# A three-layer kernel for eight images: pads copied within SBUF, later loads queued behind the first image's queries, the memory fill over three images, and a new order of the pieces on every engine

## The chip, the cores and the metric

The kernel runs on one core of one Trainium2 chip. The metric is the time of the device for one execution, in microseconds. Everything stands in one block of five instruction streams: TensorE (PE), VectorE (DVE), ScalarE (ACT), GpSimd (POOL) and SyncE (SP, which only issues transfers here). Each stream runs its own instructions in the order in which they are written, and the streams meet at semaphores.

## The reference

Eight images of 16x16 tokens with 192 channels go through three layers:

```python
# layer A: windowed attention with relative positions, windows of 14x14, 12 heads of 16, then an MLP
xn  = layer_norm(x); win = pad_to_windows(xn)            # padded tokens are zero, so their keys are the bias
attn = softmax(scale * q @ k.T + rel_h + rel_w)          # over the 196 places of a window
x   = x + (attn @ v) @ proj_w + proj_b
x   = x + gelu(layer_norm(x) @ fc1_w + fc1_b) @ fc2_w + fc2_b
# layer B: causal attention over the 256 tokens, 12 heads of 16, on the normalised x, added to x
# layer C: mixture of experts: softmax gate over 8 experts, the best two of each token
gates, idx = top_k(softmax(ln(x) @ gate_w), 2)           # renormalised
x   = x + sum_k gates_k * (gelu(ln(x) @ w1[e_k]) @ w2[e_k])
```

## The kernel before

**Steps.** Images go through a pipeline of steps. `run(step)` calls `step(a, b, c, d)` nine times, for s = 0 to 8: `a` is image s (its norm, its queries and keys of layer A and the relative positions), `b` is image s-1 (attention A and the MLP), `c` is image s-2 (attention B), `d` is image s-3 (gate, routing and the scatter of its rows to the experts' places in memory). A stage whose image does not exist does nothing. `last(c, d, e)` then finishes the last images and runs 39 tiles of 128 rows through the experts, and the tail adds the two experts' results. Every engine has its own `step` and `last`: a list written out by hand of the same pieces, which sets what waits behind what.

**How a piece of layer A reaches PE.** PE computes queries and keys of all heads with channels on the partitions (`q_a`, `k_a`). ACT writes the high part to `staged_a` (`queries_a`, `keys_a`), DVE the low part (`low_queries_a`, `low_keys_a`). SP then moves them between partitions by transfers within SBUF: `queries_in_a` (L396, 8 transfers into `s_q`, for the relative positions), `query_rows_in_a` (L405, 4 transfers into `q_rows_a`) and `keys_in_a` (L414, 4 transfers into `ks_a`); the last two wait until attention A of the image before is done. DVE and ACT also split the relative sums into `q_rows_a` (`split_odd`, `split`, `split_even`, L1281 in the helper). `max_a(0)` (L1924) is the first piece of the next step and waits for all of it, and for `mlp_done` of the image before (DVE `fc2`, L1349). `max_a` writes the raw scores, `reduce_a` on DVE takes their maxima, `row_a` sends these back as one more row of the queries, and `attend_a` computes scores, exponentials (ACT `exp_a`) and sums.

**Layer B** is the same in small: `keys_in_b` (L435) and `queries_in_b` (L428), 4 transfers each; `max_b_of(0)` (L2057) waits for both; `reduce_b`, `row_b`, `attend_b`, `output_b`, `out_b` follow, and `store_t2` (L457) and the norm for the gate hang on `out_b`.

**The pads.** Keys of padded tokens are the key bias. DVE's `pads` builds them once in `staged_pad`; SP writes them to memory (`pad_scratch`, L364) and reads them back into `ks_a` (L370).

**The fill.** `xs_dram`, the sorted rows for the experts, is filled with a blank row first: 32 transfers of 388 KB (`fill`, L387), 16 in step 0 and 16 in step 1. The first `scatter` (step 3) waits for all.

**Loads.** Before the steps SP issues the first image, the weights of layer A, the tables, and then, behind the pads, `mlp_loads` (10 transfers), `route_loads` (3) and `late_loads` (10, layer B and the gate). In step 8 and in `last` come 24 transfers of the experts' weights.

Of the kernel before, what the change touches and what calls it, by code (L numbers as in the profile page):

```python
# [30 lines left out]
TOK = S * S  # L31
# [26 lines left out]
RING = 4  # L58
SCALE_A, SCALE_B = 0.25, 0.0625
# [13 lines left out]
def build(nc, a, out):  # L73

    pad_scratch = nc.dram_tensor("pad_scratch", (2, DC, 2, WIN), F32, kind="Internal").ap()
# [3 lines left out]
    with ExitStack() as keep:  # L79
        ps = [keep.enter_context(nc.psum_tensor(f"ps{u}", [P, 4, 512], F32)) for u in range(2)]  # L80

        def sem(name):

            return keep.enter_context(nc.semaphore(name))

        layers(nc, a, pad_scratch, t2_dram, xs_dram, y_dram, ps, sem, out)


def layers(nc, a, pad_scratch, t2_dram, xs_dram, y_dram, ps, sem, out):
    with ExitStack() as ctx:  # L90
# [166 lines left out]
        def sems(*names):  # L257
# [4 lines left out]
        pad_ready, pad_out, pad_in, ones_set, rows_set, zeros_set, zero_out, fixed, qk_set, went_pad, dve_set = sems(  # L262
            "pad_ready", "pad_out", "pad_in", "ones_set", "rows_set", "zeros_set", "zero_out", "fixed", "qk_set", "went_pad", "dve_set")
# [55 lines left out]
        def by_new_groups(dst, src):  # L319
# [7 lines left out]
                       (k_bias[:, :], a["k_bias"]), (v_bias[:, :], a["v_bias"]))  # L327
# [21 lines left out]
        def _(sp):  # L349
# [18 lines left out]
            for r in (HIGH, LOW):  # L368
                for g in range(2):
                    sp.dma_start(ks_a[r:r + 2 * HD, g:HEADS:2, TOK:KEYS].bitcast(F32),  # L370
                                 pad_scratch[g].rearrange("(h c) s n -> (c s) h n", c=HD)).then_inc(pad_in, 16)
            for dst, src in mlp_loads:
                sp.dma_start(dst, src).then_inc(mlp_in, 16)
            for dst, src in route_loads:
                sp.dma_start(dst, src).then_inc(route_in, 16)
            for dst, src in late_loads:
                sp.dma_start(dst, src).then_inc(late_in, 16)
# [119 lines left out]
            def step(a, b, c, d):  # L497
                for i in b:
                    row_a(i)
                    expert_weights(1)(i)  # L500
                for i in c:
                    keys_in_b(i)
                for i in b:
                    expert_weights(2)(i)
                for i in c:
                    queries_in_b(i)
                for i in a:
                    queries_in_a(i)
                for i in b:
                    expert_weights(4)(i)  # L510
                for i in c:
                    row_b(i)
                for i in b:
                    expert_weights(5)(i)
                for i in a:
                    fill(0)(i)
                    fill(1)(i)
                    fill(2)(i)
                    fill(3)(i)
# [4 lines left out]
                for i in b:  # L524
                    next_x(i)
                    expert_weights(0)(i)
                for i in a:
                    query_rows_in_a(i)
                for i in c:
# [2100 lines left out]
```

## Time and profile before

| | us |
|---|---|
| median of 3 runs | 978.9 (978.24 to 981.94) |
| profiled execution, its own time | 970.29 |
| its span | 968.4 |

The mean clock granted to TensorE over the span is 0.816 of full speed. A step is taken here from the start of `max_a(0)` to the start of the next one. Busy times are of one engine; "idle before" is the time that the engine sat before the row, and the arrow names what ended it. Several terms below are sums over the six inner steps (s = 2 to 7).

### The profile page before, as it was taken

To read this page: it belongs to the slowest core of one execution; us is meant where nothing else is said; L and a number is where in the kernel's file an instruction comes from. 1 tells how busy PE (TensorE), PEld (TensorE's weight loads), DVE (VectorE), ACT (ScalarE), POOL (GpSimd) and SP (SyncE) were. 2 spreads that over 40 slices of the span, in tenths; PEclk is the share of its full clock that TensorE was granted. 3 is DMA by queue.
4 is the path that set the end of the run, shared out by engine and by line. 5 is a ranking of instruction groups with operands and counts; after the bars stand their busy time and mean duration, and the time that the engine had idled before them with its cause. 6 is when DMAs were issued, how large, how long until landed. Compare 5 with 4: busy or idle time off the path is not lost.

```text
span 968.4 us, 15924 instructions
## 1 busy us (share of the span) xinstructions
PE 735.0 (76%) x5772; PEld 639.4 (66%) x5772; DVE 440.1 (45%) x1076; ACT 331.2 (34%) x724; POOL 157.0 (16%) x293
## 2 busy tenths in 40 slices
PE   0507847968996896796797889638868799999990
PEld 0405636856785775685686678526647799989990
DVE  3424524556476356466556647515443522222223
ACT  4102413333352341442344235112416343534430
POOL 5000101110031021121013003001220231111110
PEclk9657878797697697788779769757959899999996
DMA  5990872132122303214213121264650011131116
GB/s 129 209 242 6 208 162 71 30 83 62 39 58 42 100 18 82 75 34 91 66 35 90 41 68 37 55 165 114 190 143 6 26 55 51 42 100 42 42 38 203
DMA packets 73938, 81.11 MB, mean 84 GB/s; under 512 B 11410, under 2 KB 61230, under 8 KB 73862
## 3 DMA queue, kind: packets, MB, share of 16 engines
q1 hardware_dynamic: 70454, 73.08, 30.6%
q0 software_dynamic: 3408, 7.02, 2.0%
q8 instruction: 47, 0.77, 0.3%
q14 instruction: 29, 0.24, 0.1%
HBM read 25.16 MB, written 23.17 MB: 50 GB/s over the span
## 4 chain that ended last, share of the span: by engine, by line
PE 52%; SPq 18%; DMA 13%; DVE 8%; issue 5%; ACT 2%; POOL 1%; another core or an unknown queue 0%; DVEq 0%; POOLq 0%; ACTq 0%
PE ps L2191 7%; PE ps L2174 5%; PE ps L2175 5%; SPq L387 4%; DMA ks_a<-staged_a 4%; DMA qs_b<-staged_b 4%; PE ps L1924 3%; PE ps L2057 3%; PE ps L1963 3%; PE ps L2074 3%; PE ps L1835 3%; PE ps L1948 3%; PE ps L1836 2%; SPq L435 2%; SPq L405 2%
## 5 line engine op out<-in xcount | busy, mean ns | idle before, releaser
L1924 PE MATMUL ps<-ks_a,q_rows_a 128*98 128x196 f32 x192 | 40.8, 351 | 88.0 <-DMA ks_a<-staged_a 50.6
L1372 DVE TENSOR_REDUCE max_b<-ps 128x3 f32<-128x384 f32 x96 | 51.5, 551 | 107.7 <-PE ps L2074 105.6
L1924 PEld LDWEIGHTS ps<-ks_a,q_rows_a 128*98 128x98 f32 x192 | 30.9, 229 | 97.8 <-issue 79.8
L2174 PE MATMUL ps<-rows_t,w_tile 97*128 97x128 f32 x468 | 91.9, 278 | 0.1
L2175 PE MATMUL ps<-rows_t,w_tile 96*128 96x128 f32 x468 | 90.9, 275 | 0.0
L2191 PE MATMUL ps<-w_exp,hid_t 128*128 x468 | 86.4, 336 | 5.4 <-DVE y_out L1540 4.0
L899 ACT ACTIVATE probs_a<-ps 98x392 f32<-98x392 f32 x96 | 47.8, 498 | 120.2 <-PE ps L1951 116.4
L1305 DVE TENSOR_REDUCE max_rows_a<-ps 98x4 f32<-98x784 f32 x48 | 46.7, 973 | 87.3 <-PE ps L1924 86.5
L2191 PEld LDWEIGHTS ps<-w_exp,hid_t 128*128 128x128 f32 x468 | 77.8, 195 | 7.5 <-issue 7.4
L2174 PEld LDWEIGHTS ps<-rows_t,w_tile 97*128 97x128 f32 x468 | 73.3, 193 | 1.0 <-DVE rows_t L1532 0.6
L2057 PE MATMUL ps<-mask_q,ident 128*128 128x256 bf16 x96 | 36.1, 376 | 48.1 <-DMA qs_b<-staged_b 38.7
L2175 PEld LDWEIGHTS ps<-rows_t,w_tile 96*128 96x128 f32 x468 | 71.4, 192 | 0.0
L1523 DVE COPY w_tile<-w_exp 96x768 f32 x39 | 21.7, 558 | 91.9 <-PE ps L2175 84.4
L702 POOL DMA_INDIRECT y_dram<-y_out,tile_x x39 | 37.8, 969 | 146.8 <-DVE y_out L1540 138.1
L1948 PE MATMUL ps<-q_rows_a,ks_a 128*98 128x196 f32 x192 | 51.2, 361 | 6.0 <-DMA q_rows_a<-max_at 3.0
L935 ACT ACTIVATE probs_b<-ps 128x384 f32<-128x384 f32 x96 | 42.1, 488 | 31.2 <-PE ps L2087 27.4
L959 ACT ACTIVATE hid_t<-ps 128x384 f32<-128x384 f32 x78 | 37.2, 484 | 43.7 <-PE ps L2175 43.4
L2057 PEld LDWEIGHTS ps<-mask_q,ident 128*128 128x128 bf16 x96 | 11.6, 121 | 54.0 <-DMA qs_b<-staged_b 39.5
L2074 PE MATMUL ps<-ks_b,qs_b 128*128 128x256 f32 x96 | 44.3, 461 | 0.0
L1951 PEld LDWEIGHTS ps<-q_rows_a,ks_a 128*128 128x128 f32 x192 | 43.1, 276 | 0.0
L1948 PEld LDWEIGHTS ps<-q_rows_a,ks_a 128*98 128x98 f32 x192 | 36.9, 236 | 9.2 <-ACT probs_a L900 4.1
L1951 PE MATMUL ps<-q_rows_a,ks_a 128*128 128x60 f32 x192 | 42.2, 308 | 0.0
(230 smaller groups left out, 1648.2 us busy)
## 6 DMA issues: line engine op xcount, KB each, us to landing
xs_dram<-blank SPq DMA_DIRECT2D x32, 388.0 KB, 9.5
w_exp<-in_e_w SPq DMA_DIRECT2D x16, 576.0 KB
s_q<-staged_a SPq DMA_DIRECT2D x64, 96.0 KB, 3.2
q_rows_a<-staged_a SPq DMA_DIRECT2D x32, 192.0 KB, 3.9
ks_a<-staged_a SPq DMA_DIRECT2D x32, 192.0 KB, 4.4
ks_b<-staged_b SPq DMA_DIRECT2D x32, 192.0 KB, 3.2
qs_b<-staged_b SPq DMA_DIRECT2D x32, 192.0 KB
tile_x<-xs_dram SPq DMA_DIRECT2D x39, 97.0 KB
```

The source lines that it names most:

```text
L899: ac.activation(probs_a[0:HALF, p % 3, e, 0:2 * WIN], BANK_W[0:HALF, e, 0:2 * WIN], ACT.Exp)
L935: ac.activation(probs_b[:, p % 3, e, :], BANK_C[:, e, 0:384], ACT.Exp).then_inc(pr_b, 1)
L1305: dv.tensor_reduce(max_rows_a[0:HALF, 0:2, 2 * p:2 * p + 2].rearrange("p q e -> p e q"), BANK_W[0:HALF, :, 0:2 * WIN].rearrange("p e (q k) ...
L1372: ins = dv.tensor_reduce(max_b3[:, h, :], BANK_C[:, h % 3, 0:384].rearrange("p (a k) -> p a k", a=3), AX.X, ALU.max, negate=True).then_inc ...
L1924: ins = pe.matmul(BANK_W[0:HALF, e, q * WIN:(q + 1) * WIN], qs_a[:, 2 * p + e, q * HALF:(q + 1) * HALF], ks_a[:, 2 * p + e, 0:WIN], start= ...
L1948: pe.matmul(bank[0:HALF, k * WIN:(k + 1) * WIN], ks_a[:, h, k * HALF:(k + 1) * HALF], qs_a[:, h, 0:WIN], start=True, stop=True)
L1951: ins = pe.matmul(bank[:, 2 * WIN + k * OUT:2 * WIN + (k + 1) * OUT], ks_a[:, h, WIN + k * P:WIN + (k + 1) * P], qs_a[:, h, WIN:TOK], star ...
L2057: pe.matmul(bank.rearrange("p (a k) -> p a k", a=2)[:, :, 0:P], ident16[:, :], mask[:, :, :], start=True, stop=False, skip_group_check=True)
L2074: pe.matmul(bank[:, P:3 * P], qs_b[:, h, P:2 * P], ks_b[:, h, 0:2 * P], start=False, stop=True, skip_group_check=True).then_inc(m_ps_b, 1)
L2174: pe.matmul(dst, w1_tile[t % 2][:, 0, cols], rows_t[t % 2][:, 0, :], start=True, stop=False)
L2175: ins = pe.matmul(dst, w1_tile[t % 2][0:DC, 1, cols], rows_t[t % 2][0:DC, 1, :], start=False, stop=True)
L2191: ins = pe.matmul(TILE_Y[:, 0:D], hid_t[t % 2][:, f, :], w_exp[:, bass.ds(e, 1), 2 * MLP + f * D:2 * MLP + (f + 1) * D].rearrange("p e d - ...
```

## The change

The pads no longer go through memory: four transfers copy them from `staged_pad` to `ks_a`, as `keys_in_a` does for real keys (the key bias is loaded in the matching order of partitions). Their issue, and that of the later layers' loads, moves into `step(0)`: routing and MLP loads and the pads ahead of `queries_in_a`, the loads of layer B and of the gate behind `query_rows_in_a`. The 32 fills go over images 0, 1 and 2 (10, 11 and 11), and fewer of them stand ahead of the queries' transfers. Then the pieces of every engine's list are put in a new order. On SP `keys_in_b` now stands ahead of `row_a`, `keys_in_a` right behind `row_b`, and `query_rows_in_a` behind `store_t2`; the experts' weights come behind layer B's transfers. What a piece computes is unchanged.

```diff
@@ SP, loads @@
-            sp.wait_ge(pad_ready, 2)
-            for part in range(2):
-                sp.dma_start(pad_scratch[:, :, part].rearrange("g r n -> r g n"),
-                             staged_pad[:, 4 * part:4 * part + 2, 0:WIN]).then_inc(pad_out, 16)
-            sp.wait_ge(pad_out, 32)
-            sp.wait_ge(rows_set, 1)
...
+            def load_pads(i):
+                if i == 0:
+                    sp.wait_ge(rows_set, 1)
+                    for part in range(2):
+                        sp.wait_ge(pad_ready, part + 1)
+                        for r in (HIGH, LOW):
+                            sp.dma_start(ks_a[r + part:r + 2 * HD:2, :, TOK:KEYS].bitcast(F32),
+                                         staged_pad[:, 4 * part:4 * part + 2, 0:WIN]).then_inc(pad_in, 16)
...
-                    each = FILLS // 8
-                    if i < 2:
-                        for n in range((4 * i + j) * each, (4 * i + j + 1) * each):
+                    if i < FILLED:
+                        part, parts = 4 * i + j, 4 * FILLED
+                        for n in range(FILLS * part // parts, FILLS * (part + 1) // parts):
@@ SP, step @@
+                for i in c:
+                    keys_in_b(i)
                 for i in b:
                     row_a(i)
+                for i in c:
+                    queries_in_b(i)
+                for i in a:
+                    load_route(i)
+                    load_mlp(i)
+                for i in b:
+                    expert_weights(0)(i)
+                for i in a:
+                    load_pads(i)
+                for i in b:
                     expert_weights(1)(i)
-                for i in c:
-                    keys_in_b(i)
+                for i in a:
+                    queries_in_a(i)
+                for i in c:
+                    row_b(i)
+                for i in b:
+                    expert_weights(4)(i)
+                for i in a:
+                    keys_in_a(i)
+                for i in c:
+                    clear_row_b(i)
+                for i in a:
+                    fill(0)(i)
+                for i in b:
+                    expert_weights(5)(i)
+                    expert_weights(3)(i)
+                for i in c:
+                    store_t2(i)
+                for i in a:
+                    query_rows_in_a(i)
+                    fill(1)(i)
+                    load_late(i)
                 for i in b:
                     expert_weights(2)(i)
-                for i in c:
-                    queries_in_b(i)
-                for i in a:
-                    queries_in_a(i)
...
+                    next_x(i)
+                for i in a:
                     fill(2)(i)
                     fill(3)(i)
...
-                for i in a:
-                    query_rows_in_a(i)
+
+            def last(c, d, e):
+                biases(0)
+                expert_weights(7)(B - 1)
                 for i in c:
                     clear_row_b(i)
-                for i in a:
-                    keys_in_a(i)
-
-            def last(c, d, e):
-                expert_weights(7)(B - 1)
-                biases(0)
-                for i in c:
                     queries_in_b(i)
-                expert_weights(6)(B - 1)
-                for i in c:
                     keys_in_b(i)
                 tile_rows(0)
+                expert_weights(6)(B - 1)
@@ POOL, step: seen_now, twins and scatter of d go ahead of query_windows of a @@
+                for i in d:
+                    seen_now(i)
+                for i in a:
                     to_windows(i)
...
                 for i in d:
                     twins(i)
                     scatter(i)
+                for i in a:
+                    query_windows(i)
@@ ACT, step: key_rows_set behind channels_a, tables_high ahead of it @@
                 for i in a:
                     weights_set_a(i)
-                    key_rows_set(i)
...
+                for i in a:
+                    tables_high(i)
...
                     channels_a(i)
...
+                for i in a:
+                    key_rows_set(i)
@@ DVE, step @@
+                for i in a:
+                    pads(i)
                 for i in b:
                     reduce_a(2)(i)
                 for i in a:
                     sums_for_a(i)
-                    pads(i)
+                for i in d:
+                    weigh(i)
...
                     reduce_a(4)(i)
+                for i in c:
+                    low_keys_b(i)
+                for i in b:
                     reduce_a(5)(i)
...
                     out_b(i)
                     sums_for_g(i)
+                    norm_g(i)
                 for i in a:
                     split_even(i)
-                for i in c:
-                    norm_g(i)
                 for i in b:
                     fc2(i)
@@ PE, step @@
+                for i in d:
+                    gate(i)
                 for i in b:
                     max_a(0)(i)
                     max_a(1)(i)
-                for i in d:
-                    gate(i)
...
                     attend_a(0)(i)
                     attend_a(1)(i)
+                    attend_a(2)(i)
+                for i in c:
+                    max_b_of(0)(i)
+                for i in b:
+                    attend_a(3)(i)
...
-                for i in c:
-                    max_b_of(0)(i)
-                    max_b_of(1)(i)
-                for i in b:
-                    attend_a(2)(i)
-                    attend_a(3)(i)
@@ PE, last: q_b, v_b_all, totals, k_b (before: q_b, count, k_b, v_b_all, totals) @@
```

## Rows read from the trace of the kernel before

**Rows 1.** The page: the chain that ended last, shares of the span by engine
```profile
PE 52%; SPq 18%; DMA 13%; DVE 8%; issue 5%; ACT 2%; POOL 1%; another core or an unknown queue 0%; DVEq 0%; POOLq 0%; ACTq 0%
```

**Rows 2.** Stretches: us; busy PE, PEld, DVE, ACT, POOL; clock, DMA share, GB/s
```profile
0.00:75.14 75.14, 15.38 (x65) 10.68 (x65) 23.49 (x42) 15.90 (x20) 15.12 (x34) 0.72 0.84 189
75.14:139.68 64.54, 42.85 (x360) 34.87 (x360) 27.78 (x57) 19.80 (x49) 6.72 (x19) 0.79 0.63 139
139.68:612.78 473.10, 389.57 (x3205) 327.15 (x3206) 267.62 (x658) 169.27 (x413) 77.20 (x166) 0.80 0.25 60
```

**Rows 3.** Timeline of SP's queue, first 75 us: start, length, line, transfer, count
```profile
14.65 0.43 SPq L361 DMA_DIRECT2D probs_a<-in_masks  x1
...
33.73 5.13 SPq L396 DMA_DIRECT2D s_q<-staged_a  x8
38.90 20.97 SPq L387 DMA_DIRECT2D xs_dram<-blank  x16
59.92 3.24 SPq L405 DMA_DIRECT2D q_rows_a<-staged_a  x4
63.21 2.68 SPq L414 DMA_DIRECT2D ks_a<-staged_a  x4
```

**Rows 4.** Timeline of the other engines, first 80 us [idle before, what ended it]
```profile
9.19 4.71 ACT L835 CAST ks_a<-probs_a 64x5424 fp32r<-64x5424 f32 x1 [0.20 <-DMA probs_a<-in_slot_rows]
...
30.29 0.59 ACT L851 ACTIVATE staged_a<-ps 96x512 fp32r<-96x512 f32 x1 [5.99 <-PE ps L1836]
...
42.21 3.54 PE L1878 MATMUL ps<-s_q,rel_w 128*64 128x96 f32 x24 [6.79 <-DMA s_q<-staged_a]
...
49.69 3.78 DVE L1281 TENSOR_TENSOR q_rows_a<-rel_sum,q_rows_a 29x1176 fp32r<-29x1176 f32 x6
```

**Rows 5.** Timeline of the second step: SP, then DVE, then PE
```profile
103.46 20.22 SPq L387 DMA_DIRECT2D xs_dram<-blank  x16
...
127.09 0.56 DVE L1349 TENSOR_TENSOR x<-ps,x_2b 128x384 f32<-128x384 f32 x1 [4.64 <-PE ps L2033]
...
139.68 0.95 PE L1924 MATMUL ps<-ks_a,q_rows_a 128*98 128x196 f32 x4 [12.63 <-DMA ks_a<-staged_a]
```

**Rows 6.** Timeline of one inner step: SP, then DVE
```profile
398.69 2.53 SPq L428 DMA_DIRECT2D qs_b<-staged_b  x4
...
445.57 0.36 SPq L457 DMA_DIRECT2D t_dram<-x  x1
...
446.54 2.54 SPq L405 DMA_DIRECT2D q_rows_a<-staged_a  x4
...
450.03 2.61 SPq L414 DMA_DIRECT2D ks_a<-staged_a  x4
...
449.47 0.55 DVE L1349 TENSOR_TENSOR x<-ps,x_2b 128x384 f32<-128x384 f32 x1
```

**Rows 7.** Busy time in stretches of that inner step
```profile
378.30:387.40 9.10, 8.46 (x36) 7.21 (x37) 7.37 (x23) 0.64 (x2) 0.00 (x0) 0.50 0.00 0
...
400.47:404.89 4.42, 0.01 (x2) 0.01 (x2) 0.00 (x0) 0.70 (x3) 0.00 (x0) 0.57 0.78 170
404.89:418.10 13.21, 13.21 (x144) 11.61 (x145) 6.36 (x15) 4.96 (x15) 1.73 (x6) 0.50 0.21 61
...
450.32:456.80 6.48, 0.00 (x1) 0.03 (x1) 0.61 (x4) 0.64 (x2) 0.90 (x2) 0.65 0.87 155
```

**Rows 8.** Transfers issued in that inner step: count, KB each, median us to landing
```profile
q_rows_a<-staged_a SPq DMA_DIRECT2D x4, 192.0 KB, 3.8
```

**Rows 9.** The chain of waits, first 140 us: start, length, what
```profile
62.56 8.94 DMA q_rows_a<-staged_a
```

**Rows 10.** Timeline of PE, the ninth step and what follows it
```profile
648.95 0.40 PE L2057 MATMUL ps<-mask_q,ident 128*128 128x256 bf16 x1 [13.24 <-DMA qs_b<-staged_b]
...
718.70 0.37 PE L2057 MATMUL ps<-mask_q,ident 128*128 128x256 bf16 x1 [9.43 <-DMA ks_b<-staged_b]
```

**Rows 11.** Busy time in one stretch of the ninth step
```profile
648.95:667.00 18.05, 18.05 (x193) 15.43 (x196) 8.27 (x18) 5.26 (x16) 0.00 (x0) 0.50 0.01 2
```

More of the change, by code:

```diff
@@ L503, in step @@
                 for i in b:
-                    expert_weights(2)(i)
+                    row_a(i)
                 for i in c:
@@ L711, in step @@
                     rstds("a")(i)
+                for i in d:
+                    seen_now(i)
+                for i in a:
                     to_windows(i)
-                    query_windows(i)
-                    blank_rows(i)
-                for i in b:
-                    rstds("m")(i)
-                    add_b2(i)
                 for i in d:
@@ L1548, in step @@
                     reduce_a(0)(i)
-                for i in d:
-                    tables(i)
                 for i in c:
@@ L1638, in last @@
                     weigh(i)
-                    locate(i)
                 for i in c:
                     low_queries_b(i)
-                    low_keys_b(i)
                 for i in d:
+                    locate(i)
                     tables(i)
                 for i in c:
+                    low_keys_b(i)
                     reduce_b(0)(i)
@@ L1648, in last @@
                     reduce_b(2)(i)
-                tile_w1(0)
-                for i in c:
                     reduce_b(3)(i)
@@ L2196, in step @@
             def step(a, b, c, d):
+                for i in d:
+                    gate(i)
                 for i in b:
@@ L2199, in step @@
                     max_a(1)(i)
-                for i in d:
-                    gate(i)
                 for i in c:
@@ L2213, in step @@
                     max_a(4)(i)
-                for i in d:
-                    count(i)
                 for i in a:
@@ L2270, in step @@
                 for i in a:
-                    rel_rows(2)(i)
+                    rel_rows(1)(i)
+                for i in d:
+                    totals(i)
                 for i in c:
@@ L2281, in step @@
                 for i in c:
[L2282 removed]
                     attend_b(3)(i)
+                for i in a:
+                    rel_columns(2)(i)
                 for i in b:
                     transpose_m(i)
[L2286 to L2288 removed]
                 for i in c:
@@ L2291, in step @@
                     attend_b(5)(i)
+                for i in a:
+                    rel_columns(3)(i)
                 for i in b:
@@ L2344, in last @@
                     attend_b(1)(i)
+                tile_fc1(1)(1)
+                for i in c:
+                    attend_b(2)(i)
+                    attend_b(3)(i)
                 tile_transpose(2)
                 for i in c:
-                    attend_b(2)(i)
+                    attend_b(4)(i)
+                tile_fc2(0)
                 tile_transpose(3)
-                for i in c:
-                    attend_b(3)(i)
-                tile_fc1(1)(1)
-                for i in c:
-                    attend_b(4)(i)
                 tile_fc1(0)(2)
-                tile_fc2(0)
                 for i in c:
@@ L2360, in last @@
                     attend_b(6)(i)
+                    output_b(i)
                 tile_fc2(1)
-                for i in c:
-                    output_b(i)
                 tile_fc1(0)(3)
-                tile_fc1(1)(3)
                 for i in c:
                     transpose_g(i)
+                tile_fc1(1)(3)
                 for i in e:
@@ L2370, in last @@
                 tile_fc2(2)
+                for i in e:
+                    count(i)
                 tile_transpose(4)
                 for i in e:
-                    count(i)
+                    totals(i)
                 tile_transpose(5)
-                for i in e:
-                    totals(i)
                 tile_fc1(0)(4)
```

225 lines of the change are left out of this document (106 added, 119 removed).

## The prediction

> **What bounds the kernel now.** I read the chain of waits first, then busy time by stretch, then the timeline around the longest waits of PE. PE has half of the chain, but SP's queue and transfers have 31% [rows 1]: the kernel waits where TensorE has nothing to do. The stretches show where. The first step lasts 75.14 us with PE busy for 15.38, the second 64.54, and the six inner steps 473.10, or 78.85 each, at a granted clock of 0.80 [rows 2].
>
> In the first step SP reaches the queries' transfers only at 33.73, behind 23 loads and the detour of the pads, then spends 20.97 on 16 fills before it can issue the query rows (59.92) and the keys (63.21) [rows 3]. All other work for the next step is over at 49.69 + 3.78 = 53.47 [rows 4]. In the second step the MLP of the first image is done at 127.09 + 0.56 = 127.65, but PE starts at 139.68, because 16 fills of 20.22 stand ahead of the query rows and the keys [rows 5].
>
> An inner step has two holes [rows 6, 7]. At its end the keys are the last transfers in SP's queue (450.03), and PE is idle from 450.32 to 456.80. In the middle, layer B's queries are issued last at 398.69 to 401.22, and PE is idle for 4.42. Behind each hole the granted clock is 0.50, that is 1.2 of 2.4 GHz: for 9.10 us behind the first and for 13.21 behind the second, where PE is busy all the time.
>
> **The change part by part, in microseconds against the profiled execution's 970.3.**
>
> *First step.* SP's prelude ends at 14.65 + 0.43 = 15.08 as before. Now 13 loads follow at 5.13 / 8 = 0.64 each at most [rows 3], until 23.4, then the pads. They wait for `rows_set`, because ScalarE's copy of the key rows moves behind `channels_a`. The copy's 4.71 falls into ScalarE's idle 5.99 ahead of the first queries [rows 4]; without that cover it would cost its 4.71. The queries are written at 30.29 + 0.59 = 30.9. I let SP begin their transfers at 32.5, between 30.9 and 34, as the norm of the image now stands behind `pads` on VectorE, which costs it about 1 us by my estimate. That is 1.2 before the 33.73 of now, so PE's relative rows go from 42.21 to 41.0 and the split ends at 52.3 instead of 53.47. Behind the queries come 5.13 of issue, keys (2.68), two fills (2 x 20.97 / 16 = 2.6) and the query rows (3.24): all issued by 46.1. The last one lands 3.8 after its issue in an inner step [rows 8] and 8.94 in the chain with 16 fills ahead [rows 9]: 49.2 to 54.4. So the first step ends at 52.3 (at most 54.4): **-22.8**, between -20.7 and -24.4. The layer-B loads and the other eight fills (6.4 and 10.5) follow by 63, before SP is needed again.
>
> *Second step.* Three fills (3.8) instead of 16 stand ahead of the query rows, so these are issued 16.4 earlier, at 108.7, and land by 118 even at 8.94. Then the MLP decides: 127.65 and 0.25 that I allow for the release, against 139.68: **-11.8**. The fills that move to the third step follow its query rows in the queue; 8 of them last 8 x 1.3 = 10.4 and end before layer B needs the queue some 10 us into the next step. Without that distance the fourth step would pay up to 10 once.
>
> *The hole at the start of an inner step.* The keys now go out behind `row_b`, in the middle of the step. The last transfers that `max_a(0)` waits for are then the query rows, straight behind `store_t2`: issued from about 445.9 to 448.5 instead of the keys' 450.03 to 452.64 [rows 6]. The last issue starts at 447.9 and lands at 451.7 with 3.8 [rows 8]; PE starts at 452.0 instead of 456.80: **-4.8**. VectorE is the next to be late: `fc2` ends at 450.02 [rows 6], and with `norm_g` now ahead of `split_even` I estimate it within 1 us of that, still before 452.0. `gate` moves into the rest of the hole and costs nothing; without the hole its few matmuls come back.
>
> *The hole in the middle.* `keys_in_b` goes ahead of `row_a`, because `low_keys_b` now stands ahead of the last `reduce_a` and of the routing, so four of the eight transfers are under way when the queries are issued, and PE gets `attend_a(2)` to do meanwhile. The 4.42 goes. What follows, 13.21 at half clock with PE busy throughout, would be 6.6 at full clock; VectorE's 6.36 in that stretch [rows 7] is the floor just below. I take 4.0 of the 6.6 back, as the three engines release one another there and will not all be full; the ends are 0 and 6.6. Together **-8.4**, between -4.4 and -11.0.
>
> What half clock costs here: PE is busy for 8.46 + 13.21 = 21.7 of one inner step at 1.2 GHz, so 10.8 of 78.5 are lost [rows 7]. The Trainium skill's page "TensorE: Matmul & The Clock Gate" (section "What's actually happening") says that for modeling the ramp penalty stays below 1% of a typical kernel's span. By that the clock would give back under 9.7 in the whole kernel instead of the 27 that I take (six times 4.0, and 3 in the ninth step), and the median would come out at 868 or more; the trace does not agree, with its 10.8 in a single step.
>
> *What an inner step pays.* `weigh` and `low_keys_b` now stand ahead of the last `reduce_a`, and so ahead of `row_a` and `attend_a`. VectorE is busy for 7.37 of the 9.10 there, so it has 1.73 to hide them [rows 7]; I charge 1.0, between 0 and 1.73. The scatter's four issues move from the second half of the step into its first third on POOL, ahead of `query_windows`, whose input comes later still: nothing, unless the routing is late. Sum of an inner step: -4.8 - 8.4 + 1.0 = -12.2, six times **-73.2**.
>
> *Ninth step.* Experts' weights no longer stand ahead of layer B's transfers, so the wait of 13.24 goes [rows 10]. Of the 18.05 at half clock behind it [rows 11] up to 9.0 could come back; PE still idles ahead of `attend_a`, so I take 3: **-16.2**, between -13.2 and -22.2.
>
> *After the steps.* Layer B's keys overtake the weights of one expert, but PE computes them behind the values now. Of the 9.43 wait [rows 10] I take **-3**, between 0 and -9.4. The order of the 39 tiles is kept nearly whole; I expect nothing there.
>
> Sum: 22.8 + 11.8 + 73.2 + 16.2 + 3 = 127.0, so 970.3 - 127.0 = 843.3. The median of the runs was 978.9, 1.0089 times the profiled execution's time; by the same factor 843.3 becomes **851**.
>
> **Rivals.**
> 1. *The waits go, the clock stays.* PE keeps half clock in the middle of the steps. For it: PE runs at 0.50 for 13.21 and 18.05 while busy throughout [rows 7, 11], so being busy does not bring the clock back at once. Against it: without the hole it should not drop. The inner step gains 4.8 + 4.4 - 1.0 = 8.2, the ninth 13.2: 22.8 + 11.8 + 49.2 + 13.2 + 3 = 100.0, so 870.3, **878** as a median. The clock page of the Trainium skill named above comes close to this case.
> 2. *The hole at the start stays.* If the query rows need the 8.94 of [rows 9], PE starts at 447.9 + 8.94 = 456.8, as now. For it: transfers share the engines with the scatter and `next_x`. Against it: no 16 fills are ahead. The inner step gains 7.4: 98.2 in all, **880**.
> 3. *More than forecast.* The whole 6.6 in the middle, nothing charged for VectorE, the ninth step and what follows at their ends: 22.8 + 11.8 + 6 x 15.8 + 22.2 + 9.4 = 161, **817**; half way to it, 834.
> 4. *Slower.* The new order spreads PE's work so thin at the start of a step that the clock drops there and stays at 0.50. Each microsecond of PE work that runs at full clock now costs one more. An inner step has 64.9 of PE work [rows 2], about 43 of it at full clock [rows 7]; all of it at half gives 6 x 43 = 258 against the 100 of rival 1: 158 more than now, **1138**. It decides from 100 / 6 = 16.7 per step. For it: clocks come back late. Against it: idle PE is what precedes each drop in these rows, and there is less of it.
>
> **Chances.** The runs spread by 0.4% (978.24 to 981.94), so 0.5% is about what a measurement tells from no change. Forecast (836 to 866) 0.45, rival 3 0.13, rival 1 0.22, rival 2 0.13, rivals 1 and 2 together (3.4 per step, 71 in all, 907) 0.02, slower 0.03, no difference 0.02. Range 826 to 895: it leaves out the far end of rival 3, both holes staying, and the last two. Faster 0.95, same 0.02, slower 0.03.
>
> **What would show it.** Right: `max_a(0)` of the first image near 52, of the second near 105, inner steps of about 66.6; the wait ahead of it ended by the query rows and near 2 us; no wait for layer B's queries in the middle; a granted clock near 1.00 from the middle of a step on; no SP row of 20 us. Wrong: the first `max_a(0)` behind 55 (pads or key rows on the path), inner steps above 70, a clock of 0.50 behind `attend_a`, or a new wait of PE for VectorE at the start of a step.

## The result, and the profile of the changed kernel

| | before | changed |
|---|---|---|
| median of 10 runs each, us | 979.6 (972.7 to 985.9) | 819.0 (813.3 to 832.1) |
| profiled execution: own time, span, us | 970.29, 968.4 | 815.53, 813.7 |
| mean granted clock | 0.816 | 0.922 |

The ratio is 0.836, with a 95% interval of 0.8325 to 0.8395: 160 us less, where the forecast was 127 less in the profiled executions and 128 in the medians. The direction was right; 819 lies below the range of 826 to 895. It is the size that rival 3 gave (817). In the profiled executions the difference is 970.29 - 815.53 = 154.8. A few executions are slower whatever the kernel; the ratios leave them out, and the one profile of old_last is of such an execution, so its steps are not split below.

The page first. PE has 62% of the chain that ended last, and SP's queue, which had 18%, has 4% [rows 1]. The row PEclk is the granted clock, in tenths, in 40 slices of the span.

```profile
PEclk9858999999999999989999995986998999999995
...
PE 62%; DVE 15%; DMA 7%; issue 6%; ACT 4%; SPq 4%; POOL 1%; another core or an unknown queue 0%; DVEq 0%; ACTq 0%; POOLq 0%
```

By stretches (columns as in [rows 2]): the first step, the second, the six inner ones together, the ninth up to the first `gate` of `last`, and what follows.

```profile
0.00:53.44 53.44, 15.70 (x65) 11.04 (x65) 22.68 (x42) 15.89 (x20) 16.68 (x34) 0.83 0.68 152
53.44:104.37 50.93, 41.70 (x359) 33.80 (x360) 27.13 (x54) 19.74 (x49) 5.69 (x17) 0.85 0.80 188
104.37:475.70 371.33, 343.06 (x3214) 284.67 (x3214) 258.17 (x662) 167.06 (x413) 69.76 (x166) 0.97 0.34 91
475.70:537.81 62.11, 54.46 (x466) 45.30 (x466) 34.03 (x91) 22.74 (x56) 9.86 (x19) 0.84 0.51 144
537.81:813.70 275.89, 226.47 (x1672) 216.39 (x1672) 85.52 (x229) 103.19 (x186) 49.07 (x57) 0.91 0.24 74
```

Against [rows 2] the first step is 21.7 shorter, the second 13.6, the six inner steps 101.8, or 17.0 each. Their clock went from 0.80 to 0.97. The ninth step is 62.11 instead of 83.26 (612.78 to the same `gate` at 696.04), 21.2 less. What follows takes 275.89 instead of 272.36.

SP's queue in the first two steps (answers to [rows 3] and [rows 5]). No row is longer than 6.56 us, and the query rows (L412) leave at 42.57 and 88.60 instead of 59.92 and behind 123.68:

```profile
29.34 2.70 SPq L368 DMA_DIRECT2D ks_a<-staged_b  x4
33.56 5.06 SPq L403 DMA_DIRECT2D s_q<-staged_a  x8
38.67 2.58 SPq L421 DMA_DIRECT2D ks_a<-staged_a  x4
41.29 1.24 SPq L394 DMA_DIRECT2D xs_dram<-blank  x2
42.57 3.14 SPq L412 DMA_DIRECT2D q_rows_a<-staged_a  x4
...
88.60 2.53 SPq L412 DMA_DIRECT2D q_rows_a<-staged_a  x4
...
94.77 6.56 SPq L394 DMA_DIRECT2D xs_dram<-blank  x5
```

PE's rows (last item: the idle time before, and what ended it). The first `max_a(0)` starts at 53.44, released by VectorE's split, the second at 104.37, released by the MLP's last addition. In an inner step, that from 226.06, PE comes to `max_b_of(0)` without a wait (L2077), and what it waits for at the end is no transfer but ScalarE's copy for `gate`, 0.82; then `max_a(0)` follows without a wait:

```profile
53.44 0.81 PE L1944 MATMUL ps<-ks_a,q_rows_a 128*98 128x196 f32 x3 [5.83 <-DVE q_rows_a L1298]
```

```profile
104.37 0.58 PE L1944 MATMUL ps<-ks_a,q_rows_a 128*98 128x196 f32 x4 [0.74 <-DVE x L1366]
```

```profile
249.30 0.27 PE L2077 MATMUL ps<-mask_q,ident 128*128 128x256 bf16 x1
...
287.02 0.36 PE L1860 MATMUL ps<-w_gate,xt_g 97*128 97x8 f32 x2 [0.82 <-ACT xt_g L815]
...
287.91 0.31 PE L1944 MATMUL ps<-ks_a,q_rows_a 128*98 128x196 f32 x1
```

The same step in stretches: `max_a(0)` to `row_a`, to the end of `attend_a(1)`, to `row_b`, to the end of `transpose_g`, to the next `max_a(0)`. The clock is 1.00 throughout; compare [rows 7]. It is so in this one of the six inner steps only: in the five others it is 0.50 for 3.4 us near the start, in one of them for 6.8, and that start lasts 16.12 instead of 14.51.

```profile
226.06:240.57 14.51, 12.07 (x74) 8.41 (x73) 13.49 (x39) 4.63 (x9) 3.84 (x14) 1.00 0.12 33
...
246.91:261.01 14.10, 13.57 (x224) 11.66 (x224) 9.83 (x24) 6.50 (x22) 1.72 (x7) 1.00 0.26 75
261.01:286.22 25.21, 23.87 (x198) 20.56 (x198) 17.30 (x43) 13.81 (x31) 2.78 (x5) 1.00 0.28 71
286.22:287.91 1.69, 0.89 (x8) 0.92 (x9) 1.48 (x6) 0.64 (x2) 0.00 (x0) 1.00 0.73 154
```

### The profile page after: what moved, and what is told of

Its sections match the earlier page's. It is cut to its first block, busy times and chain, and to the rows that moved or that the text cites. A ratio compares the mean times of both kernels' runs of the same rounds, so it can differ in the third digit from the quotient of the medians.

```text
span 813.7 us, 15918 instructions
## 1 busy us (share of the span) xinstructions
PE 681.4 (84%) x5772; PEld 591.2 (73%) x5772; DVE 427.5 (53%) x1076; ACT 328.6 (40%) x724; POOL 151.0 (19%) x293
## 4 chain that ended last, share of the span: by engine, by line
PE 62%; DVE 15%; DMA 7%; issue 6%; ACT 4%; SPq 4%; POOL 1%; another core or an unknown queue 0%; DVEq 0%; ACTq 0%; POOLq 0%
PE ps L2211 8%; PE ps L2194 6%; PE ps L2195 6%; PE ps L1855 5%; PE ps L1856 5%; PE ps L2053 4%; PE ps L2026 4%; DVE max_rows_a L1322 3%; PE ps L2077 3%; DVE max_rows_a L1326 3%; PE ps L1968 2%; PE ps L1898 2%; PE ps L2116 2%; DMA y_dram<-y_out,tile_x 2%; PE ps L2107 2%
## 5 line engine op out<-in xcount | busy, mean ns | idle before, releaser
L1389 DVE TENSOR_REDUCE max_b<-ps 128x3 f32<-128x384 f32 x96 | 49.1, 544 | 84.2 <-PE ps L2094 82.3
L1540 DVE COPY w_tile<-w_exp 96x768 f32 x39 | 21.7, 557 | 101.7 <-PE ps L2195 96.4
L1944 PE MATMUL ps<-ks_a,q_rows_a 128*98 128x196 f32 x192 | 34.8, 311 | 18.5 <-DVE max_rows_a L1322 11.3
L1968 PE MATMUL ps<-q_rows_a,ks_a 128*98 128x196 f32 x192 | 41.8, 302 | 7.8 <-ACT probs_a L917 3.3
L1944 PEld LDWEIGHTS ps<-ks_a,q_rows_a 128*98 128x98 f32 x192 | 25.4, 193 | 27.8 <-DVE max_rows_a L1322 19.7
L986 ACT ACTIVATE b_gate<-b,tile_x 128x192 f32 x39 | 17.8, 455 | 64.0 <-DVE y_out L1557 61.4
L968 ACT COPY w_tile<-w_exp 97x768 f32 x39 | 32.3, 832 | 22.6 <-DMA w_exp<-in_e_w 14.3
L1898 PE MATMUL ps<-s_q,rel_w 128*64 128x96 f32 x256 | 29.9, 254 | 9.7 <-DMA s_q<-staged_a 3.5
L1557 DVE SCALAR_TENSOR_TENSOR y_out<-ps,tile_x,b_gate 128x192 f32<-128x192 f32 x39 | 16.3, 418 | 41.3 <-PE ps L2211 37.6
L1291 DVE TENSOR_TENSOR rel_sum<-ps,rel_sum 64x384 f32<-64x384 f32 x32 | 25.1, 811 | 22.2 <-ACT rel_sum L893 13.8
L2107 PE MATMUL ps<-qs_b,ks_b 128*128 128x256 f32 x192 | 36.2, 294 | 0.0
```

The source lines that it names most:

```text
L1389: ins = dv.tensor_reduce(max_b3[:, h, :], BANK_C[:, h % 3, 0:384].rearrange("p (a k) -> p a k", a=3), AX.X, ALU.max, negate=True).then_inc ...
L1898: return pe.matmul(dst, rel_w[:, table, :], toks, start=True, stop=True)
L1944: ins = pe.matmul(BANK_W[0:HALF, e, q * WIN:(q + 1) * WIN], qs_a[:, 2 * p + e, q * HALF:(q + 1) * HALF], ks_a[:, 2 * p + e, 0:WIN], start= ...
L1968: pe.matmul(bank[0:HALF, k * WIN:(k + 1) * WIN], ks_a[:, h, k * HALF:(k + 1) * HALF], qs_a[:, h, 0:WIN], start=True, stop=True)
L2107: ins = pe.matmul(bank[:, k * TOK:TOK + k * P], ks_b[:, h, k * P:(k + 1) * P], qs_b[:, h, k * P:TOK], start=False, stop=True, skip_group_c ...
```

## The experiments

All twelve are measured as ratios to the kernel before on the same chip in the same set of runs (its median there was 982 to 989, so ratios are compared rather than times). The table splits the six inner steps by PE's rows in each profile, in us over all six. "Start" is `max_a(0)` to `row_a`, "middle" `row_a` to `row_b`, "tail" `row_b` to the end of `transpose_g`, "end" from there to the next `max_a(0)`.

| kernel | ratio (95%) | start | middle | tail | end | sum |
|---|---|---|---|---|---|---|
| before | 1 | 92.5 | 186.9 | 155.7 | 38.0 | 473.1 |
| changed | 0.836 (0.8325 to 0.8395) | 87.7 | 124.9 | 148.5 | 10.2 | 371.3 |
| warm_mid | 0.974 (0.966 to 0.983) | 95.4 | 154.8 | 157.0 | 38.3 | 445.4 |
| warm_both | 0.970 (0.961 to 0.979) | 84.0 | 154.8 | 156.2 | 52.1 | 447.2 |
| transfers_only | 0.904 (0.896 to 0.911) | 89.7 | 181.3 | 157.9 | 7.9 | 436.8 |
| orders_only | 0.978 (0.969 to 0.987) | 88.6 | 166.3 | 148.2 | 39.7 | 442.8 |
| keys_late | 0.883 (0.874 to 0.892) | 86.5 | 165.4 | 148.3 | 10.2 | 410.4 |
| keys_late_warm | 0.866 (0.857 to 0.875) | 86.4 | 148.3 | 149.9 | 11.0 | 395.7 |
| attend_late | 0.867 (0.862 to 0.873) | 85.6 | 160.9 | 148.3 | 10.2 | 405.1 |
| tail_pe | 0.854 (0.848 to 0.860) | 87.4 | 134.4 | 158.0 | 10.2 | 390.1 |
| weigh_late | 0.834 (0.827 to 0.842) | 83.2 | 128.1 | 148.4 | 10.2 | 370.0 |
| changed_again | 0.831 (0.827 to 0.835) | 87.2 | 126.3 | 148.4 | 10.2 | 372.1 |
| full_clock | 0.829 (0.824 to 0.833) | 83.3 | 124.0 | 148.6 | 11.4 | 367.3 |
| old_last | 0.835 (0.827 to 0.843) | | | | | |

**The clock by itself: warm_mid and warm_both.** The waits of the kernel before stay; PE gets work in them: `warm(n)` issues n matmuls of `ident` on `ident` into a free part of a PSUM bank, and nobody reads them.

```diff
@@ PE, step of the kernel before; warm(40) in warm_both alone @@
                     attend_a(1)(i)
+                    warm(28)
...
                 for i in c:
                     transpose_g(i)
+                    if i < B - 2:
+                        warm(40)
```

> The kernel before, with 28 dummy matmuls of `ident` on `ident` on PE between `attend_a(1)` and `max_b_of(0)`: about 4.2 us of work that nobody reads, in the wait of 4.42 us for layer B's queries. Theory (a wait of PE costs its own length and then the half clock behind it): the wait stays as long, but the 13.21 us behind it run at full clock and last 6.6 to 8.5, so each of the six inner steps is shorter by 4.7 to 6.6 us, 28 to 40 in all; about 936 to 948 against 976 of the kernel before. Rival (the engines release one another in that stretch, so that the clock is not what sets its length): it stays near 13 and the time within 5 us of the kernel before.

> As warm_mid, and 40 more dummy matmuls (about 6 us) behind `transpose_g`, in the wait at the end of a step. Theory: the start of the next step runs at full clock too; VectorE's maxima set its pace there, so the 15.83 us from `max_a(0)` to `row_a` become about 14.5, as in the changed kernel: 1.3 per step, 8 in all beside warm_mid, 928 to 940. Rival (VectorE sets the start of a step whatever the clock): the same time as warm_mid within 3 us.

`max_b_of(0)` to `row_b` in the step of [rows 7] of the kernel before; then the start of a warm_mid step and the same stretch in it; then the start of a step and the filled end of one of warm_both:

```profile
404.89:424.12 19.23, 19.05 (x225) 16.43 (x225) 10.34 (x24) 6.27 (x19) 1.73 (x6) 0.66 0.15 42
```

```profile
372.58:389.15 16.57, 15.64 (x79) 12.83 (x79) 12.70 (x33) 4.34 (x8) 2.11 (x8) 0.68 0.00 1
...
401.66:414.95 13.29, 13.12 (x227) 11.53 (x224) 9.99 (x24) 5.81 (x19) 1.80 (x6) 1.00 0.25 62
```

```profile
302.55:315.92 13.37, 12.18 (x83) 9.32 (x81) 12.31 (x33) 4.34 (x8) 2.11 (x8) 1.00 0.00 1
...
368.00:376.69 8.69, 8.69 (x81) 8.69 (x80) 0.61 (x4) 0.64 (x2) 0.90 (x2) 1.00 0.66 117
```

In warm_mid `max_b_of(0)` to `row_b` lasts 13.29 at a clock of 1.00; over the six steps of the kernel before it is 123.4, or 20.6 each. So the clock is worth 7.3 per step in the middle. That the other engines got ahead while the dummies ran does not explain it: VectorE has 24 and ScalarE 19 instructions in the stretch in either kernel. The 28 dummies held PE for 6.33 (395.33 to 401.66) instead of 4.2 and ran past the landing, which gave 1.9 of it back; the kernel is 2.6% faster, 25 us, just under the 28 to 40 that the theory asked. In warm_both the start falls from 15.9 to 14.0 per step (95.4 to 84.0 over six; in the kernel before it is 15.4), with VectorE's 33 instructions in it either way. But the 40 dummies last 8.69 where the wait was 6.4, so the two times are not separated (958.7 and 962.5). By the stretches, though not by the times, the clock counts at the start too, against the rival; what is left there is mostly VectorE's (12.31 of 13.37).

**Half of the change each: transfers_only and orders_only.** No diff is needed: SP's part of the change alone, and the four other engines' new orders alone.

> The changed kernel with the old order of pieces on PE, ScalarE, VectorE and GpSimd: only SP's part of the change (pads, loads, fill over three images, SP's order). Theory (the hole at the start of a step goes by SP's order, the hole in the middle needs the other engines' orders): first two steps 34 us less, the six inner steps 4.8 less each, the ninth 13 less, so about 76 in all: near 900. The middle keeps its wait of about 4 us and its half clock, as `keys_in_b` now stands ahead of `row_a` but its second half still waits for `low_keys_b` behind the last `reduce_a`. Rival (SP's order does nearly all): 840 or less.

> The kernel before with the new order of pieces on PE, ScalarE, VectorE and GpSimd; pads, loads, fill and SP's order as before. Theory: no gain in the first two steps, the hole at the start of an inner step stays (6.5 us, by the keys), the hole in the middle goes nearly, as the keys are ready earlier and `attend_a(2)` fills 2.5 us: 8 to 9.5 per inner step, so 48 to 57, near 922. Rival (the new orders need SP's): within 10 us of the kernel before.

transfers_only came out near its theory (893.6 where about 900 was expected), but without the wait of about 4 us that the theory kept in the middle. orders_only missed: 22 us less than the kernel before, where 48 to 57 were expected and the rival had at most 10. Over the six steps the one saves 36.3 and the other 30.3; together they would make 66.6, and the change saves 101.8. What is missing is in the middle. This is PE in the middle of a step of transfers_only (first the rows, then stretches from `max_b_of(0)` on):

```profile
343.48 0.42 PE L1961 MATMUL ps<-q_rows_a,ks_a 128*98 128x196 f32 x2 [1.71 <-DMA q_rows_a<-max_at]
...
347.31 0.39 PE L2070 MATMUL ps<-mask_q,ident 128*128 128x256 bf16 x1 [0.78 <-DMA qs_b<-staged_b]
```

```profile
347.31:350.00 2.69, 2.69 (x14) 2.60 (x14) 1.12 (x2) 0.53 (x2) 0.00 (x0) 0.50 0.00 0
350.00:355.00 5.00, 5.00 (x65) 4.16 (x65) 1.95 (x6) 3.07 (x9) 0.86 (x3) 0.50 0.27 79
355.00:360.00 5.00, 5.00 (x66) 4.34 (x66) 2.81 (x8) 1.31 (x4) 0.86 (x3) 0.50 0.28 82
360.00:365.00 5.00, 5.00 (x23) 4.51 (x22) 2.27 (x5) 1.31 (x4) 0.00 (x0) 0.50 0.01 2
365.00:368.74 3.74, 3.57 (x65) 2.63 (x63) 2.27 (x6) 0.14 (x1) 0.00 (x0) 0.98 0.00 0
```

The 4.42 is nearly gone: 1.71 for `row_a`'s transfer, which now queues behind the keys, and 0.78 for the queries. Yet the clock is at 0.50 for 17.7 us, in which PE is busy all the time: no shorter than the 13.21 behind the old wait. In orders_only the keys and queries still land late (waits of 1.80 to 5.25), and the clock falls in five of the six steps. Not every wait costs the clock: in the first of the six the wait is 1.80 and the stretch behind it runs at 1.00.

```profile
182.00 0.28 PE L2064 MATMUL ps<-mask_q,ident 128*128 128x256 bf16 x1 [1.80 <-DMA qs_b<-staged_b]
```

```profile
182.00:193.74 11.74, 11.40 (x169) 9.77 (x169) 9.84 (x24) 3.66 (x13) 0.86 (x3) 1.00 0.22 61
```

Each half leaves waits in the middle, and in or behind them the clock fell in 11 of 12 steps. Both halves together leave none at `max_b_of(0)`.

**One edit undone in the changed kernel: keys_late, keys_late_warm, attend_late.**

```diff
@@ keys_late: SP, step @@
-                for i in c:
-                    keys_in_b(i)
                 for i in b:
                     row_a(i)
                 for i in c:
+                    keys_in_b(i)
                     queries_in_b(i)
@@ keys_late_warm: the same, and on PE @@
                 for i in c:
+                    warm(16)
                     max_b_of(0)(i)
@@ attend_late: PE, step (SP as changed) @@
                     attend_a(1)(i)
-                    attend_a(2)(i)
                 for i in c:
                     max_b_of(0)(i)
+                    max_b_of(1)(i)
                 for i in b:
+                    attend_a(2)(i)
                     attend_a(3)(i)
                 for i in c:
-                    max_b_of(1)(i)
                     max_b_of(2)(i)
```

> The changed kernel with one edit undone: on SP `keys_in_b` stands behind `row_a` again, ahead of `queries_in_b`. The last query transfer is then issued some 2.6 us later (247.5 instead of 244.9 in the step from 226.06) and lands about 251.2, so PE, which comes to `max_b_of(0)` at 249.30, waits about 2 us in each of the seven steps from the third to the ninth. Theory (a wait of 2 us drops the clock, which stays at half for over 10 us of busy work): each step is longer by the 2 and by 5 to 7 for the clock, 49 to 63 in all; 868 to 882 against 819. Rival (only the wait counts): 2 per step, 833.

> keys_late with 16 dummy matmuls (about 2.4 us, read by nobody) on PE ahead of `max_b_of(0)`, in the wait. Theory: the clock stays, so each step is longer than in the changed kernel by the wait alone, 2.0 to 2.6: 833 to 838, some 40 below keys_late. Rival (the clock is not what costs): no shorter than keys_late.

> The changed kernel with one edit undone on PE: `attend_a(2)` behind `max_b_of(0)` and `max_b_of(1)` again. PE then comes to `max_b_of(0)` 2.4 us earlier, ahead of the landing of the queries (last issue at 244.85 in the step from 226.06, 3.5 to land), and waits some 1.5 us. Theory (early keys and `attend_a(2)` are both needed, since any wait there drops the clock): the stretch from `max_b_of(0)` to `row_b` runs partly at half clock, 3 to 6 us per step, 20 to 40 in all above changed_again. Rival (the early keys alone keep PE busy enough): within 8 us of changed_again.

The wait and the stretch from `max_b_of(0)` to `row_b` of one step: keys_late, then keys_late_warm, then attend_late.

```profile
408.92 0.40 PE L2076 MATMUL ps<-mask_q,ident 128*128 128x256 bf16 x1 [3.69 <-DMA qs_b<-staged_b]
```

```profile
408.92:424.56 15.64, 15.57 (x169) 13.49 (x170) 10.23 (x24) 3.87 (x13) 0.86 (x3) 0.69 0.13 33
```

```profile
400.64:412.34 11.70, 11.36 (x170) 9.73 (x167) 9.83 (x24) 3.65 (x13) 0.86 (x3) 1.00 0.18 53
```

```profile
262.84 0.28 PE L2077 MATMUL ps<-mask_q,ident 128*128 128x256 bf16 x1 [1.36 <-DMA qs_b<-staged_b]
```

```profile
262.84:270.00 7.16, 7.16 (x77) 6.38 (x78) 3.53 (x8) 3.60 (x10) 0.85 (x3) 0.54 0.20 56
270.00:275.00 5.00, 5.00 (x66) 4.15 (x64) 1.89 (x5) 1.31 (x4) 0.86 (x3) 0.50 0.28 80
275.00:279.00 4.00, 4.00 (x27) 3.81 (x26) 3.58 (x9) 1.20 (x4) 0.00 (x0) 0.74 0.02 3
279.00:282.16 3.16, 3.10 (x61) 2.17 (x59) 1.60 (x5) 0.03 (x1) 0.00 (x0) 1.00 0.00 0
```

keys_late came out at the lower edge of its theory (867.5 by its median, where 868 to 882 was expected and the rival had 833), but the parts differ: the waits are 1.75 to 5.42, 3.5 on the mean, and the stretch behind them is 3.3 per step longer than in the changed kernel, not 5 to 7. Behind the wait of 1.75, in the first of the six steps, the clock did not fall. With dummies in the wait the stretch is back at 11.7 at full clock. The time falls by 17 us instead of some 40 and misses the 833 to 838 that the theory gave, as there was less for the clock to give and PE, held by dummies or by what was left of the wait, still comes late to `max_b_of(0)`. attend_late is the sharpest: a wait of 1.36 and then half clock to about 277, with PE busy throughout. Its six waits sum to 8.5, its middle is 34.6 longer than that of changed_again: 1.4 per step for the wait and, by difference, 4.4 for the clock. The kernel is 36.3 slower than changed_again, where the theory gave 20 to 40 and the rival at most 8. So early keys alone do not suffice.

**The start, the tail and what follows: weigh_late, tail_pe, old_last.**

```diff
@@ weigh_late: VectorE, step @@
-                for i in d:
-                    weigh(i)
                 for i in b:
                     reduce_a(3)(i)
...
                     low_queries_b(i)
+                for i in d:
+                    weigh(i)
                 for i in c:
                     reduce_b(0)(i)
@@ tail_pe: PE, step, old order from row_b to fc1(0): rel_rows(0), rel_rows(1), output_a, rel_rows(2), attend_b(0), ... @@
@@ old_last: the function last of all five engines as in the kernel before @@
```

> The changed kernel with `weigh` on VectorE behind `low_queries_b` instead of ahead of `reduce_a(3)`. Theory (VectorE sets the start of a step, busy for 13.49 of the 14.51 us there): the five instructions of `weigh` take about 0.8 us, so each of the six inner steps is shorter by 0.7 and `max_a(0)` to `row_a` lasts 13.7; 4 to 6 in all, near 814. Rival (PE sets it, or the time is given back behind it): within 2 us of the changed kernel.

> The changed kernel with the old order on PE between `row_b` and `fc1(0)` (relative rows and columns, `output_a`, layer B's scores). Theory (the 1.2 us that `row_b` to the end of `transpose_g` lost per step come from this order on PE): the stretch lasts 25.5 to 26.2 again instead of 24.7, 6 to 8 in all above changed_again. Rival (they come from the orders on ScalarE and VectorE): 24.7 stays and the time is within 3 us.

> The changed kernel with the old order behind the steps (the function `last`) on all five engines. Theory: the new order there gains nothing, since `tile_transpose(0)` now stands ahead of `max_b_of(0)` on PE and waits 9.77 us for the scattered rows where the old order waited 9.43 us for the keys; from the first gate of `last` to the end the old one takes 272.4 to 277 us, the new one 275.9. So 0 to 4 less than the changed kernel: 815 to 819. Rival (the new order gains the 3 us of the prediction and something else took it back): 3 or more above the changed kernel, 822 or more.

The start of a step of weigh_late, then the tail of a step of tail_pe:

```profile
230.63:244.40 13.77, 11.69 (x73) 8.51 (x73) 12.86 (x34) 4.63 (x9) 3.85 (x14) 1.00 0.12 35
```

```profile
207.65:233.90 26.25, 23.81 (x198) 20.54 (x198) 17.36 (x43) 13.81 (x31) 2.79 (x5) 1.00 0.27 67
```

Without `weigh` the start lasts 13.77 instead of 14.51: that charge was 0.74, and the whole is not separated from the changed kernel (0.834 beside 0.831 and 0.836). In tail_pe the tail is 26.25 and the kernel 19.5 us slower than changed_again by the medians (2.4%), where 6 to 8 were expected: 9.6 over six steps are the tail; 8.1 more are the middle, where in three of the six steps the clock fell, though PE comes to `max_b_of(0)` without a wait. So the tail's gain comes from PE's order. old_last cannot be told from the changed kernel; its interval, 8 us to either side, does not decide between the theory and the rival, which are only a few us apart.

**A version on top: full_clock.** It takes weigh_late, puts `tile_transpose(0)` behind `max_b_of(4)` in `last`, and adds dummies in three waits (5, 12 and 24).

```diff
@@ PE, step, on top of weigh_late @@
                 for i in d:
+                    warm(5)
                     gate(i)
...
                 for i in b:
+                    if i == B - 1:
+                        warm(12)
                     attend_a(0)(i)
```

> The changed kernel itself once more, on the chip of the next three, so that they have it beside them: 0.83 to 0.84 of the kernel before, inner steps of 61 to 64 us.

> The changed kernel with `weigh` behind `low_queries_b` on VectorE (0.75 per step in weigh_late), with `tile_transpose(0)` behind `max_b_of(4)` in `last`, and with dummy matmuls in three waits of PE: 5 ahead of `gate`, 12 ahead of `attend_a(0)` in the ninth step (wait of 2.66 us), 24 ahead of `max_b_of(0)` in `last` (wait of 9.77 us). Theory: 5 from `weigh`, 3 from the ninth step, 3 behind the steps, 2 from steps in which the clock does not fall: some 10 to 13 less than changed_again, 1.2 to 1.6 per cent. Rival (what is left is not the clock's, or the dummies stand in the way): within 3 us of changed_again.

It is 2.9 us below changed_again, 813.2 against 816.1, and the intervals overlap: not shown to be faster. Its inner steps save 4.8 over six: 3.9 at the start, where `weigh` stood, and 2.3 in the middle, less 1.2 for the dummies at the end. The stretch behind the steps is 279.16 beside 280.04 of changed_again: the dummies and the moved piece gave nothing there. The rival stands, against the 10 to 13 of the theory: little was left for the clock.

## Why the prediction was right or wrong

| term | forecast | measured (profiled executions) |
|---|---|---|
| first step | -22.8 | -21.7 |
| second step | -11.8 | -13.6 |
| six inner steps | -73.2 | -101.8 |
| ninth step | -16.2 | -21.2 |
| after the steps | -3 | +3.5 |
| sum | -127.0 | -154.8 |

*First and second step: right.* `max_a(0)` starts at 53.44 and 104.37, forecast 52.3 and 105, and is released by what was forecast, VectorE's split and the MLP. SP began the queries' transfers at 33.56 and not at 32.5, which is about the 1.1 that the first step gave less.

*The term that failed is the clock in the middle of an inner step.* "I take 4.0 of the 6.6 back": warm_mid, where the stretch holds the same work and the clock is 1.00, gives 7.3 per step, above even the upper end of 6.6. Two things were wrong. The cut from 6.6 to 4.0, made because the engines release one another, was not there: at full clock the step that I read gets 5.9 of the 6.6 back (19.23 to 13.29). And the 13.21 came from one step. In it `max_b_of(0)` to `row_b` lasts 19.23, while three of the six steps have 21.2 to 22.4: the half clock lasts longer there, and one step stood for six. In all the middle gave 10.3 (186.9 - 124.9 over six) against 8.4, which leaves 10.3 - 7.3 = 3.0 for the wait, which is 4.2 on the mean of the six steps. The rows place most of the missing 1.2, though no run separates it: `attend_a(2)` takes 2.39 where it now stands (246.91 to 249.30) and 1.93 in warm_mid (402.36 to 404.29), `max_b_of(0)` to `row_b` takes 11.71 where 13.29 - 1.93 would be 11.36, and the one step in which the clock fell in the middle takes 2.2 more there, 0.4 over six.

*The charge for VectorE had its sign reversed by what it left out.* "I charge 1.0" for `weigh` and `low_keys_b`; the start became 0.8 shorter instead. `weigh` alone does cost 0.74. But the half clock at the start costs 1.4 to 1.9 per step (warm_both beside the kernel before and beside warm_mid), for which the sum has no term, and `gate` left the stretch.

*The hole at the start of a step: right in size, the cause of what is left another.* 4.6 against 4.8. What is left is 1.70, `gate` with its wait for ScalarE, and not the query rows; these had landed. In transfers_only, where `gate` stands behind, PE does wait for them, 0.76 to 1.50, close to the forecast 2.

*The tail was missed.* 1.2 per step from `row_b` to the end of `transpose_g`, by PE's order (tail_pe); the prediction has no term for it.

Together: 1.9 + 1.8 - 0.2 + 1.2 = 4.7 of the 4.8 that an inner step gave beyond the forecast, 28.6 over six. The second step gave 1.8 more and the ninth 5.0, the first 1.1 and what follows 6.5 less: 27.8 in all. The other 4 of the 32 by which 851 missed 819 are the factor to the median, 1.0043 instead of 1.0089.

*Ninth step: 5.0 too small, but not for the term that was forecast.* From `row_a` to `row_b` it takes 24.59 instead of 40.04 (489.57 to 514.16, before 629.14 to 669.18): 15.5 of the 16.2. The clock still fell there. The other 5.7 are the start (13.87 instead of 16.36) and what stands behind `row_b` (23.65 instead of 26.86), two places where the sum has no gain for it. This is `max_b_of(0)` to `row_b`, before and changed:

```profile
648.95:669.18 20.23, 19.26 (x213) 16.34 (x213) 9.52 (x22) 5.26 (x16) 0.00 (x0) 0.55 0.05 7
```

```profile
499.68:514.16 14.48, 13.40 (x163) 11.76 (x157) 9.15 (x22) 3.83 (x12) 0.00 (x0) 0.67 0.42 119
```

The step varies with the clock: 62.11 in this execution, 57.71 in changed_again, where that stretch takes 10.78 at 0.96.

*After the steps: not right, and not settled.* Of the keys' wait of 9.43 nothing came back; `tile_transpose(0)` now stands ahead of `max_b_of(0)` and waits about as long:

```profile
559.64 0.64 PE L2179 MATMUL ps<-ident,tile_x 128*96 128x128 f32 x2 [9.77 <-DMA tile_x<-xs_dram]
```

That order is not the whole cause. In full_clock, with `tile_transpose(0)` moved away, PE waits 5.48 a little later for ScalarE's copy of an expert's weights, and the stretch is no shorter:

```profile
559.94 0.66 PE L2180 MATMUL ps<-ident,tile_x 128*96 128x128 f32 x2 [5.48 <-ACT w_tile L968]
```

The +3.5 is no loss that a run shows: with the very same code behind the steps, profiled executions took 274.3 (tail_pe) to 280.3 (attend_late).

*The rivals.* Rival 1, the waits go and the clock stays, is close to what transfers_only and attend_late do, with shorter waits and half clock behind them; the change left no wait at `max_b_of(0)`. Its "without the hole it should not drop" was right in five of the six steps, and a hole a third as long still dropped it. Rival 2 is out, rival 4 too. Rival 3 was the right case at 0.13, and its 15.8 per step were still too few for 17.0. That its 817 lies so close to 819 is in part luck: the 9.4 that it had behind the steps did not come, and the inner steps made up for it.

warm_mid alone gave 25 us, 2.6% (1.7 to 3.4), for half clock that had been put to full. By the rule from the Trainium skill's page "TensorE: Matmul & The Clock Gate" (section "What's actually happening"), a ramp penalty below 1% of a typical kernel's span, it would by estimate have been under 9.7; the measurement decides against the rule here. attend_late lost 4.4 us per step to the clock, on the mean of six. The section "HAM oscillation — how this bites in real kernels" of that page of the Trainium skill tells of a loop that waits for a transfer in every turn and starts every turn at the slow clock; with that the trace of attend_late agrees, where the clock fell behind the wait in all six steps.

## What to carry to other kernels

Price a wait of PE as its length plus the half clock behind it, and read that second part in every turn of the loop, not in one. Two edits that each leave a short wait can be worth little apart and much together, so do not add their gains. A few dummy matmuls in a wait are a cheap way to measure what the clock is worth before anything is reordered; what they run past the end of the wait has to be taken off (1.9 per step in warm_mid).

## What the runs showed of the hardware

A wait of 1.36 us was followed by some 13 us at 1.2 GHz although PE was busy for all of it (attend_late). A wait is no sure sign, though, and no wait no safety. Of the 24 inner steps with a wait at `max_b_of(0)` (transfers_only, orders_only, keys_late, attend_late) the clock fell in the middle in 22; waits of 1.80 and 1.75 left it at 2.4 GHz. Of the 30 without one (changed, changed_again, weigh_late, tail_pe, full_clock) it fell in 7. In weigh_late it did so once for 10.2 us behind waits of 0.34 and 0.20; in the changed kernel it fell near the start of five of the six steps behind waits of 0.74 to 1.01. No run here shows what decides it. The stretch in weigh_late, then one in the changed kernel:

```profile
435.64:445.84 10.20, 10.20 (x130) 8.68 (x129) 4.46 (x10) 4.37 (x14) 1.77 (x7) 0.50 0.26 78
```

```profile
167.87:171.27 3.40, 3.40 (x14) 2.61 (x13) 3.23 (x14) 2.14 (x4) 0.00 (x0) 0.50 1.12 285
```

In the middle of a step of the changed kernel it fell once, for 3.4 us behind waits of 0.35 and 0.87, and that step took 63.53 instead of 61.85:

```profile
308.70:311.00 2.30, 1.08 (x9) 0.92 (x8) 0.00 (x0) 1.50 (x6) 0.07 (x1) 1.00 0.58 146
311.00:314.60 3.60, 3.60 (x60) 3.10 (x59) 0.86 (x2) 1.89 (x6) 0.85 (x3) 0.53 0.18 53
314.60:324.00 9.40, 9.40 (x157) 8.37 (x155) 8.29 (x20) 3.45 (x12) 0.86 (x3) 1.00 0.24 66
```

So the time that half clock lasted did not follow the length of the wait: 17.7 us behind 1.71 and 0.78, 13 behind 1.36, 13.21 behind 4.42 [rows 7], 10.2 behind 0.34 and 0.20, 3.4 behind 0.35 and 0.87.
